# Attention scores of a recommendation tower: accumulating DMAs add the pair sums of all chunks but the last, and mix, transposes and scores move behind the fourth step

## The diff under test

`one_stream(n)` names the chunks whose pair sums are added by a DMA: all but the last, where it was the even ones. Each half of the buffer `high` has its own counters of aligned and added sums. GpSimd issues a chunk's two DMAs ahead of the gathers of the chunk five later, where it was behind the gathers of the chunk six later. Mix and transposes (`guests`) stand behind the fourth step of an even chunk, and all scores behind the fourth step of the next chunk (after the guests, where there are any). ScalarE copies the guests' banks at the start of the odd chunk. On VectorE the softmax's maximum, its weights and the end of the mix move by two steps or more. `score` itself is the same but for its count of operands.

```diff
--- before.py
+++ after.py
@@ -71,9 +71,8 @@
 PER_ROWS = Q // 2
 SLOTS = 2 * PAIRED
 SUM_BEHIND = 2
-ADDED_BEHIND = 6
+ADDED_BEHIND = 5
 RING = 3
-GUESTS_AT = R // 2
 H1, H2 = 512, 256
 BLOCK = 512
 BLOCKS = B // BLOCK
@@ -128,18 +127,27 @@
 
 def guest_slot(n, i):
 
-    return (R * WAVES * n + GUESTS_AT * WAVES + 2 * (n // 2) + i) % RING
+    return (R * WAVES * (n + 1) + 2 * (n // 2) + i) % RING
 
 
 def wave_slot(n, j, w):
 
-    guests = 2 * (n // 2 + 1 if j >= GUESTS_AT or n % 2 else n // 2)
-    return (R * WAVES * n + WAVES * j + w + guests) % RING
+    return (R * WAVES * n + WAVES * j + w + 2 * ((n + 1) // 2)) % RING
 
 
 def high_slot(k, j):
 
     return R * k + j
+
+
+def one_stream(n):
+
+    return n < ALL_CHUNKS - 1
+
+
+def streams_until(n):
+
+    return sum(one_stream(each) for each in range(n % 2, n, 2))
 
 
 def positive(engine, semaphore, count):
@@ -193,7 +201,7 @@
         g_low = sb("g_low", [P, B // 2])
         g_size = sb("g_size", [P, B // 2])
         g_shift = sb("g_shift", [P, B // 2])
-        g_cross = sb("g_cross", [P, R * ALL_CHUNKS // 2])
+        g_cross = sb("g_cross", [P, R * ALL_CHUNKS])
 
         ids_sb = sb("ids_sb", [P, IDS + TILES + 2], I32)
         x_turn = sb("x_turn", [P, TURNS_HELD, R, D])
@@ -272,8 +280,8 @@
         raw_ready = sem("raw_ready")
         hidden_ready = sem("hidden_ready")
         sum_ready = sem("sum_ready")
-        aligned = sem("aligned")
-        added = sem("added")
+        aligned = [sem(f"aligned{i}") for i in range(2)]
+        added = [sem(f"added{i}") for i in range(2)]
         sign_ready = sem("sign_ready")
         scored = sem("scored")
         g_step = sem("g_step")
@@ -411,11 +419,11 @@
 
             def add_pairs(n):
 
-                for j in range(0, R, 2):
-                    steps = slice(high_slot(0, j), high_slot(0, j) + 2)
-                    pool.wait_ge(aligned, R * (n // 2) + j + 2)
-                    pool.wait_ge(sum_ready, SLOTS + PAIRED * (R * n + j + 2))
-                    pool.dma_start(high[:, steps, 1], high[:, steps, 0], accum_op=ALU.add).then_inc(added, 16)
+                for begin, end in ((0, R // 2), (R // 2, R)):
+                    steps = slice(high_slot(n % 2, begin), high_slot(n % 2, begin) + end - begin)
+                    pool.wait_ge(aligned[n % 2], R * streams_until(n) + end)
+                    pool.wait_ge(sum_ready, SLOTS + PAIRED * (R * n + end))
+                    pool.dma_start(high[:, steps, 1], high[:, steps, 0], accum_op=ALU.add).then_inc(added[n % 2], 16)
 
             def gather_last(t):
 
@@ -437,17 +445,25 @@
                     pool.memset(w_rows[:], 0.0).then_inc(w_rows_zeroed, 1)
                 if v % CHUNKS == 0:
                     gather_last(v // CHUNKS)
+                if v > ADDED_BEHIND:
+                    add_pairs(v - ADDED_BEHIND)
                 gather_chunk(v)
                 if v == TURNS_HELD:
                     add_pairs(0)
-                elif v > ADDED_BEHIND and v % 2 == 0:
-                    add_pairs(v - ADDED_BEHIND)
-            for n in range(ALL_CHUNKS - ADDED_BEHIND, ALL_CHUNKS, 2):
-                add_pairs(n)
+            for n in range(ALL_CHUNKS - ADDED_BEHIND, ALL_CHUNKS):
+                if one_stream(n):
+                    add_pairs(n)
 
         @block.scalar
         def _(act):
             act.sem_inc(hidden_ready, RING)
+
+            def align(n, j):
+
+                first = high[:, high_slot(n % 2, j), 0]
+                act.wait_ge(sum_ready, SLOTS + PAIRED * (R * n + j) + 1)
+                act.activation(first, first, ACT.Copy, scale=g_cross[:, R * n + j:R * n + j + 1]
+                               ).then_inc(aligned[n % 2], 1)
 
             def relu(s, n, k, j):
 
@@ -465,13 +481,6 @@
                         bias=g_shift[:, at] if half else bias[:, HALVES * pair:HALVES * pair + 1],
                         scale=g_size[:, at] if half else 1.0).then_inc(hidden_ready, 1)
 
-            def align(n, j):
-
-                first = high[:, high_slot(0, j), 0]
-                act.wait_ge(sum_ready, SLOTS + PAIRED * (R * n + j) + 1)
-                act.activation(first, first, ACT.Copy, scale=g_cross[:, R * (n // 2) + j:R * (n // 2) + j + 1]
-                               ).then_inc(aligned, 1)
-
             def copy_mix(u, slot):
 
                 act.wait_ge(ao_ready, u + 2)
@@ -509,26 +518,28 @@
                 act.activation(at[:, :, :, F:FX], fields[:, :, :, 0:SHIFTS], ACT.Copy)
                 act.activation(at[:, :, :, 0:FM], fields, ACT.Copy).then_inc(kept, count)
 
+            def keep_guests(n):
+
+                if n >= MIX_BEHIND:
+                    copy_mix(n - MIX_BEHIND, guest_slot(n, 0))
+                v = n + TURN_AHEAD
+                if v < ALL_CHUNKS:
+                    if v == CHUNKS:
+                        act.wait_ge(l1_stored, 16)
+                    if last_half(v) is not None:
+                        keep_last(v, guest_slot(n, 2))
+                    keep_turned(v, 2, guest_slot(n, 1))
+
             def chunk(n):
                 for j in range(R):
-                    if j == GUESTS_AT and n % 2 == 0:
-                        if n >= MIX_BEHIND:
-                            copy_mix(n - MIX_BEHIND, guest_slot(n, 0))
-                        v = n + TURN_AHEAD
-                        if v < ALL_CHUNKS:
-                            if v == CHUNKS:
-                                act.wait_ge(l1_stored, 16)
-                            if last_half(v) is not None:
-                                keep_last(v, guest_slot(n, 2))
-                            keep_turned(v, 1 if n == 0 else 2, guest_slot(n, 1))
-                    elif j == GUESTS_AT and n == 1:
-                        keep_turned(n + TURN_AHEAD, 1, wave_slot(n, j, 0))
-                    if n % CHUNKS == 1 and n > 1 and j < 2:
-                        exp(n // CHUNKS - 1, j)
+                    if j == 0 and n % 2 == 1:
+                        keep_guests(n - 1)
+                    if n % CHUNKS == 1 and n > 1 and 0 < j < 3:
+                        exp(n // CHUNKS - 1, j - 1)
                     relu(R * n + j, n, n % 2, j)
-                    if n % 2 == 0 and j > 0:
+                    if j > 0 and one_stream(n):
                         align(n, j - 1)
-                    elif n % 2 == 1 and j == 0:
+                    elif j == 0 and n > 0:
                         align(n - 1, R - 1)
 
             act.wait_ge(small_in, 16)
@@ -605,9 +616,8 @@
             for pair in range(PAIRED):
                 w = HALVES * pair + 1
                 dve.tensor_scalar(shift[:, pair], size[:, pair], bias[:, w:w + 1], None, ALU.mult).then_inc(g_step, 1)
-            of_even = g_sign[:].rearrange("p (n s j) -> p j n s", n=ALL_CHUNKS, j=PAIRED)[:, :, 0:ALL_CHUNKS:2]
-            dve.tensor_tensor(g_cross[:].rearrange("p (n s) -> p n s", s=R), of_even[:, 0], of_even[:, 1], ALU.mult
-                              ).then_inc(g_step, 1)
+            of_pair = g_sign[:].rearrange("p (s j) -> p j s", j=PAIRED)
+            dve.tensor_tensor(g_cross[:], of_pair[:, 0], of_pair[:, 1], ALU.mult).then_inc(g_step, 1)
 
             def multiply(s, m, tile_parity, parity):
 
@@ -681,7 +691,7 @@
                 out = bass.AP(out.tensor, out.offset, [out.ap[0], [1, Q], [Q, 2 * R]])
                 dve.tensor_reduce(out, mixed[:], AX.X, ALU.add).then_inc(ao_ready, 2)
 
-            def two_chunks(t, parity, c, mixes, softmax=False):
+            def two_chunks(t, parity, c, mixes, softmax=False, weights=False):
                 for k in range(2):
                     n = CHUNKS * t + c + k
                     dve.wait_ge(kept, n + 1)
@@ -690,23 +700,23 @@
                         multiply(STEPS * t + m, m, parity, j)
                         if j == R - 1:
                             place_signs(n, k)
-                        if softmax and k == 1 and j == 0:
+                        if softmax and k == 1 and j == 2:
                             find_max(t - 1)
                         if type(t) is not int or t > 0 or type(c) is not int or m >= SUM_BEHIND:
                             add_halves(STEPS * t + m - SUM_BEHIND, k if j >= SUM_BEHIND else 1 - k,
                                        (j - SUM_BEHIND) % R)
-                        if softmax and k == 1 and j == 3:
+                        if weights and k == 0 and j == 0:
                             fold(t - 1)
-                        if mixes and k == 0 and j == 3:
+                        if mixes and k == 1 and j == 1:
                             if type(c) is int and c == 0:
-                                finish_mix(n - MIX_BEHIND, t - 2, parity, c + CHUNKS - 2)
+                                finish_mix(n - 1 - MIX_BEHIND, t - 2, parity, c + CHUNKS - 2)
                             else:
-                                finish_mix(n - MIX_BEHIND, t - 1, 1 - parity, c - 2)
```

(47 more changed lines are left out.)

## What the kernel has to compute

```python
e = jnp.stack([tbl_0[ids[:, 0]], ..., tbl_32[ids[:, 32]]], axis=1)   # (2048, 33, 128)
row, col = np.triu_indices(33, k=1)
inner = e[:, row] * e[:, col]                                        # (2048, 528, 128)
fm = jax.nn.relu(jnp.einsum('bpd,ad->bpa', inner, attn_W) + attn_b)
scores = jnp.einsum('ba,bpa->bp', gnn_feature, fm)
attn = jax.nn.softmax(scores, axis=1)
attn_output = jnp.einsum('bp,bpd->bd', attn, inner) * 100.0
z = jnp.concatenate([gnn_feature, attn_output], axis=1)
h = jnp.concatenate([z, gnn_feature], axis=1)
h = jnp.maximum(h @ W_top1 + b_top1, 0.0)
h = jnp.maximum(h @ W_top2 + b_top2, 0.0)
y = h @ W_top3
```

## The kernel as it stood

| | |
|---|---|
| median of the timed runs | 2217.98 us (2211.75 to 2223.01) |
| the profiled execution's own time | 2210.24 us |
| span of its profile | 2208.5 us |
| TensorE busy (PE) | 2189.7 us, 99% |
| TensorE weight loads (PEld, overlapped) | 1295.2 us, 59% |
| VectorE busy (DVE) | 2093.3 us, 95% |
| ScalarE busy (ACT) | 1839.7 us, 83% |
| GpSimd busy (POOL) | 1190.8 us, 54% |
| granted TensorE clock | 0.999 of full |
| share of the chain that ended last | PE 91%, ACT 3%, issue 3% |

### Profiler output for the unedited kernel

One profiled execution on the slowest core, in us unless ns is written; L12 is line 12 of the kernel. 1 busy time (PEld: TensorE's weight loads), 2 busy tenths in 40 slices (PEclk: granted clock), 3 DMA queues, 4 the chain that ended last, 5 costly groups with the idle time before them and its releaser, 6 DMA issues.

```text
span 2208.5 us, 93025 instructions
## 1 busy us (share of the span) xinstructions
PE 2189.7 (99%) x41204; PEld 1295.2 (59%) x41204; DVE 2093.3 (95%) x1923; ACT 1839.7 (83%) x2637; POOL 1190.8 (54%) x664
## 2 busy tenths in 40 slices
PE   9999999999999999999999999999999999999998
PEld 5555556555555655555555555655556555555654
DVE  7799999999999999999999999999999999999984
ACT  7788888888888888888888888888888888888882
POOL 8764656555464564646655465554655555565100
PEclk9999999999999999999999999999999999999999
DMA  5334344344333434344343433434344343433333
GB/s 184 86 75 109 76 99 96 74 100 94 93 82 89 100 80 112 77 97 96 77 99 92 95 81 87 103 81 109 79 93 96 80 100 89 98 82 83 83 70 96
DMA packets 160540, 203.81 MB, mean 92 GB/s; under 512 B 81780, under 2 KB 82436, under 8 KB 159492
## 3 DMA queue, kind: packets, MB, share of 16 engines
q0 software_dynamic: 51712, 103.85, 24.4%
q1 hardware_dynamic: 108420, 93.96, 14.4%
HBM read 83.44 MB, written 45.10 MB: 58 GB/s over the span
## 4 chain that ended last, share of the span: by engine, by line
PE 91%; ACT 3%; issue 3%; POOL 2%; DMA 1%; DVE 0%; SPq 0%; DVEq 0%; POOLq 0%
PE raw L798 76%; PE scores L814 8%; PE raw L767 3%; POOL x_turn L400 2%; PE raw L749 2%; ACT low L463 1%; PE raw L892 1%; ACT skewed L490 1%; ACT high L463 1%; PE raw L888 0%; DMA high<-high 0%; DMA weights_scratch<-folded 0%; ACT high L472 0%; DMA x_mix<-x_scratch 0%; POOL high L418 0%
## 5 line engine op out<-in xcount | busy, mean ns | idle before, releaser
L798 PE MATMUL raw<-products,attn_wt 128*32 128x264 f32 x32768 | 1853.5, 386 | 3.7 <-ACT xt L510 1.6
L798 PEld LDWEIGHTS raw<-products,attn_wt 128*32 128x32 f32 x32768 | 1067.5, 110 | 765.7 <-ACT low L463 16.4
L619 DVE TENSOR_TENSOR products<-xt 128x2112 f32<-128x2112 f32 x512 | 1202.3, 2349 | 1.6 <-ACT xt L510 1.6
L400 POOL DMA_INDIRECT x_turn<-in_tables,ids_sb x512 | 1004.9, 1963 | 367.9 <-PE raw L749 223.7
L463 ACT ACTIVATE high<-raw,g_shift,g_size 128x528 f32<-128x528 f32 x1024 | 810.9, 792 | 106.8 <-PE raw L798 12.8
L463 ACT ACTIVATE low<-raw,small_sb 128x528 f32<-128x528 f32 x1024 | 717.2, 700 | 211.3 <-PE raw L798 194.8
L638 DVE SCALAR_TENSOR_TENSOR high<-low,g_low,high 128x528 f32<-128x528 f32 x1024 | 743.2, 760 | 40.7 <-ACT high L463 39.4
L418 POOL DMA_DIRECT2D high<-high x128 | 163.5, 1286 | 443.0 <-ACT high L472 303.5
L814 PE MATMUL scores<-high,sign_col 128*32 128x264 f32 x3072 | 197.0, 390 | 5.3 <-DMA high<-high 5.3
L472 ACT ACTIVATE high<-high,g_cross 128x528 f32<-128x528 f32 x256 | 185.4, 724 | 0.0
L814 PEld LDWEIGHTS scores<-high,sign_col 128*32 128x32 f32 x3072 | 93.6, 110 | 70.3 <-issue 7.5
(11 more groups left out here) (59 smaller groups left out, 251.1 us busy)
## 6 DMA issues: line engine op xcount, KB each, us to landing
high<-high POOLq DMA_DIRECT2D x128, 528.0 KB
x_scratch<-x_turn SPq DMA_DIRECT2D x128, 256.0 KB, 3.9
x_mix<-x_scratch SPq DMA_DIRECT2D x128, 256.0 KB
x_turn<-in_tables,ids_sb POOLq DMA_INDIRECT x512
weights_scratch<-folded SPq DMA_DIRECT2D x16, 512.0 KB
w_rows<-weights_scratch SPq DMA_DIRECT2D x64, 128.0 KB, 3.7
layer_scratch<-xt SPq DMA_DIRECT2D x1, 3072.0 KB, 14.3
high<-layer_scratch SPq DMA_DIRECT2D x2, 1024.0 KB, 6.0
```

Of the source, the lines that this page charges most:

```text
L400: return pool.indirect_dma_start(out, None, table, bass.IndirectOffsetOnAxis(ap=ids_sb[:, at:at + 1], axis=0))
L619: dve.tensor_tensor(products[parity][:].rearrange("p (q s i) -> p q s i", q=Q, i=F), left, right, ALU.mult).then_inc(products_ready, 1)
L798: last = pe.matmul(raw[UNITS * q:UNITS * (q + 1), at_ring + c, 0:HALF], attn_wt[:, UNITS * w:UNITS * (w + 1)], products[j][:, at:at + HALF ...
```

## On the chip

The edit cost 1.2% of the run time.

The changed kernel takes 2243.88 us (median; 2235.64 to 2248.41) where the kernel before took 2215.47 us in the same comparison: a ratio of 1.0124, 95% interval 1.0105 to 1.0143. It is slower by 1.2%.

The account below looks back on a forecast made before the run. TensorE sets the pace, then VectorE becomes the bound: 58 us saved on scores, less 6 for VectorE's ceiling, less 14 for waits, gives 38 us; 2218 - 38 = 2180 us, between 2160 and 2208 us.

Parts of the forecast that it names:

- The saving on TensorE: Scores of each of 63 odd chunks that join take 1.07 us instead of 1.99, saving 0.92 us each, 58 us.
- The step that failed: Accumulating DMAs counted as 162 us more on GpSimd, and the scores' wait for them expected to stay small.
- GpSimd's issue time: Two DMAs of 1.286 us more per odd chunk, 162 us on an engine a bit over half busy.
- the scores' wait for them: TensorE's scores waiting for the adding DMAs: 5.3 us in the whole run before, expected to stay small.
- VectorE as the next bound: VectorE's idle time, about 52 us over the 2085 us main loop, caps TensorE's 58 us saving, taking off 6.
- waits for ScalarE and the mix copy: Part of VectorE's idle time is real waiting, 39.4 us and 21.2 us over the run; 12 to 16 us lost.
- The named way to the other side: TensorE behind step four waits 1.2 us in each of 128 chunks, 154 us, about 2314 us; slower given 0.06.
- two triggers: Shorter scores on TensorE no longer hide the copies of the mix and transpose banks, or the doubled DMAs land late.

## Looking back

### Why the prediction was wrong

The main cause: the doubled accumulating DMAs (DMAs that add one on-chip buffer to another) take so much time on the DMA engines that the other transfers, on which the mix waits, become late. The mix is the matmul of the attention weights with the gathered rows; the scores are the matmuls that read the added sums. With the odd chunks' adds cut to an eighth of their columns, and every instruction, wait and place of the changed kernel kept, the kernel took 2172.23 us instead of 2243.88; with the odd chunks' adds left away and two operands in their scores again it took 2209.63 us, the time before the change.

Step by step:

- **The saving on TensorE was right in kind and slightly too large.** The forecast took 58 us off TensorE, 0.92 us for each of 63 chunks. With the cut adds, at the same mean clock of 0.999, TensorE was busy for 2138.6 us against 2189.7 before: 51.1 us less, with 55.7 us less for the scores themselves (197.0 to 141.3 us).

- **The step that failed: the adds were priced only as GpSimd's issue time and as the scores' wait for them.** That wait did stay small (5.3 us before, 9.0 after). What had no term in the sum is the time on the DMA engines: 3.2 us of all sixteen engines per add, 401 us in all, which raised their busy share from 0.39 to 0.58 in the stretch from 1000 to 1500 us. Averages of that size look harmless, but the transfers come in bursts, and the softmax weights of a tile are stored to DRAM and loaded back, a chain of two transfers. The store took 5.8 us to land instead of 2.8 (4.1 with half the adds in the same order), and with 3.2 us of waiting on SyncE's queue and the reload itself the weights came 2.2 us after TensorE was ready for the mix (medians). The waits ahead of the mix grew from 2.8 to 54.0 us.

- **The order on GpSimd carries the delay on, while the bytes are there.** In the changed kernel GpSimd issues a chunk's adds, which wait for ScalarE's scalings, ahead of the gathers of later rows, and the mix loads need those rows. The chain that ended last ran over TensorE for 91% before and for 17% after, with 31% on GpSimd and 31% in time that the profile books as issue. With the gathers ahead of the adds TensorE had 78% of it and the time was 2208.9 us; with the order kept and the adds cut it had 78% as well, and the time was 2172.23 us. So the order is a part of the loss with all the bytes, and none of it without them. That a late mix delays the scalings, these the adds, these the gathers and these the next mix load is how the chain reads; no run breaks this circle at a single link.

- **A term that was missing too: the clock.** The mean granted clock fell from 0.999 to 0.992. By that, about 18 us of the span of 2243.7 us are lost to the clock, against 2 us of 2208.5 before (an estimate: span times the missing share). In the page's numbers TensorE's busy time fell by 30.9 us, its idle time rose by 66.1 us, and the sum is the 35.2 us by which the span grew; without the lost clock the busy time would have fallen by about 47 us, by the same estimate. Around a wait of 2.98 us the granted clock falls from 1.00 to 0.63 in the mean of 3.5 us, and the 64 records of the mix there take 1.89 us, where they take 1.17 at full clock. The Trainium skill says in "TensorE: Matmul & The Clock Gate", Part 1, that the array's clock is gated to half when it has not been busy enough; the trace agrees with that.

- **VectorE as the next bound: not reached, and close where the adds are cut.** The forecast had VectorE cap the gain at about 52 us and waits for ScalarE and the mix copy take 12 to 16 us more, for a gain of 38. With the full adds VectorE is busy for 480.85 us of 500 and TensorE for 483.12: neither is full. With the cut adds the gain is 42 us (2214.09 to 2172.23), near the forecast, but VectorE (495.75 us) stands beside TensorE (496.17 us) and not ahead of it, and the chain that ended last is TensorE's for 78% and VectorE's for 5%. So no run shows VectorE as the bound.

- **The named way to the other side was half right.** It had late DMAs as one of two triggers, but meant the adds themselves, at 1.2 us in each chunk. The lateness fell on other transfers, and more than half of it (33 of 54 us) on one mix per tile.

- **What did not cause it by itself.** The new places: with half the adds they cost nothing (ratio 0.9989). The orders on the queues: putting the gathers ahead of the adds gave 35 us, storing the weights first 11 us, computing them a step earlier 22 us, but in the first two the scores' wait for the adds rose to 27.0 and 34.2 us; and with the cut adds the first of these orders gave nothing. With all the bytes they choose which transfer is late. GpSimd's load: it was highest (1704.0 us) in one of the two fastest runs.

The Trainium skill states in "DMA: Bandwidth & Descriptors", section on queues, rings and completion order, that each DMA engine takes turns between the queues it has work for. The runs agree: before, no packet of the adds was under way while one of 15 stores of the weights was; in the changed kernel they took 1.4 to 5.0 us of all sixteen engines during each, and the stores landed in 4.28 to 7.51 us instead of 2.74 to 4.73, the later the more there were (correlation 0.96). The packets themselves hardly became slower: plain ones of 2048 B took 99 ns before and 103 ns after, those of the adds 195 and 197 ns. That speaks for waiting for the engines and against slower access to memory, though no run took away one without the other.

### What to carry to other kernels

When work is moved from an engine to DMAs, price the DMA engines' time (here 3.2 us of all sixteen per 528 KB add) and then look for the chains of other transfers with the least slack, not only for whoever waits on the new ones. Here a DMA share of 0.39 went with 2.8 us of waits ahead of the mix and one of 0.58 with 54.0 us; at 0.60 with the gathers issued first it was 10.3 us, so the share alone does not tell. Short waits of the array can count more than their length, as the clock may fall behind them; a mean granted clock below that of before is a term of its own in the sum. And a run that keeps every instruction and wait but moves fewer bytes tells occupied DMA engines from a bad order.

### What the runs showed of the hardware

- An accumulating DMA from one place of on-chip memory to another is expensive for its bytes. Its packets of 2112 B took 197 ns each on a DMA engine (mean of 65,024 in the changed kernel), plain packets of 2048 B between DRAM and on-chip memory 103 ns, nearly twice. Packets of 264 B took 52 ns, a quarter of the time for an eighth of the bytes. The Trainium skill says in "Collectives: The Full Stack", Part 3, that a reducing transfer reads two sources per chunk; the factor here would agree with that, but no run has a plain transfer over the adds' way, so the adding is not shown to be the reason.
- Between 300 and 2110 us of the changed kernel nine waits of TensorE, of 1.94 to 3.26 us, were followed by half the clock for a few microseconds; seven others, of 1.58 to 2.53 us, were not. With the store of the weights issued first, four waits between 2.05 and 2.78 us were and six were not. By these rows the length of one wait does not tell whether the clock falls behind it. With the weights computed one step earlier, when a tile's first wait was mostly 2 us or less, the mean clock of the profiled execution was 0.998.
